# Sign changes of an eigenvalue recurrence counted on GpSimd instead of VectorE

**Profiler page.** How to read it: one execution, slowest core, us unless ns; L and a number is a source line. 1 busy time by engine, 2 the same in 40 slices (tenths; PEclk the granted TensorE clock), 3 DMA queues, 4 the chain that set the end, 5 groups by cost and what they waited for, 6 DMA issues and landing times. The chain is left out here.

```text
span 1937.9 us, 28647 instructions
## 1 busy us (share of the span) xinstructions
PE 1699.5 (88%) x7211; PEld 1053.9 (54%) x7211; DVE 1316.5 (68%) x5422; ACT 937.7 (48%) x2523; POOL 318.4 (16%) x732
## 2 busy tenths in 40 slices
PE   7999999946748788899678999999999767999998
PEld 3444667622223344223374777777767555666665
DVE  6777766678888888786668898882065575444444
ACT  3884766626433334332123666666666633333332
POOL 1222222200000000000021333333333001101100
PEclk9999997878878889899758999999999876999999
DMA  6000000000000000000100000000000000000000
GB/s 180 1 1 1 1 2 1 2 0 1 0 1 0 1 1 1 0 1 0 44 0 1 1 0 0 0 0 0 0 1 1 1 1 0 12 11 14 19 11 22
DMA packets 14558, 16.04 MB, mean 8 GB/s; under 512 B 1780, under 2 KB 11768, under 8 KB 13816
## 3 DMA queue, kind: packets, MB, share of 16 engines
q1 hardware_dynamic: 14456, 14.95, 2.9%
HBM read 10.75 MB, written 4.19 MB: 8 GB/s over the span
## 5 line engine op out<-in xcount | busy, mean ns | idle before, releaser
L1320 PE MATMUL psum<-wide,Wih 128*128 128x512 f32 (+1 forms) x504 | 324.5, 761 | 119.0 <-DVE win_o L1374 61.2
L1593 PEld LDWEIGHTS psum<-Whh,hT 128*128 128x128 f32 x2048 | 248.4, 192 | 61.7 <-issue 55.4
L1593 PE MATMUL psum<-Whh,hT 128*128 128x128 f32 x2048 | 249.3, 275 | 0.0
L1576 PE MATMUL psum<-wide,Wih 128*128 (+1 forms) x516 | 242.7, 593 | 1.0 <-PEq L1500 1.0
L1320 PEld LDWEIGHTS psum<-wide,Wih 128*128 128x128 f32 x504 | 103.8, 210 | 249.0 <-issue 101.5
L1624 ACT ACTIVATE scaled<-psum,weight 128x128 f32<-128x128 f32 x512 | 145.9, 369 | 125.4 <-PE psum L1593 125.4
L1645 POOL TENSOR_TENSOR total<-total,scaled 128x512 f32<-128x512 f32 x112 | 143.0, 1277 | 244.9 <-ACT scaled L1624 244.9
L232 PE MATMUL psum<-tab 128*128 128x512 f32 x320 | 179.2, 646 | 0.0
L1610 ACT ACTIVATE hT<-psum,b 128x512 f32<-128x512 f32 x258 | 167.7, 696 | 6.9 <-PE psum L1576 5.8
L1323 PE MATMUL psum<-win_o,Whh 128*128 128x512 f32 (+1 forms) x288 | 137.8, 561 | 0.0
L1323 PEld LDWEIGHTS psum<-win_o,Whh 128*128 128x128 f32 x288 | 60.9, 211 | 118.1 <-issue 118.1
(11 more groups left out here) (545 smaller groups left out, 3157.7 us busy)
## 6 DMA issues: line engine op xcount, KB each, us to landing
out<-x SPq DMA_DIRECT2D x16, 256.0 KB, 3.4
tab<-in_tables SPq DMA_DIRECT2D x1, 1378.5 KB, 6.4
Wih<-in_Wih SPq DMA_DIRECT2D x1, 1024.0 KB, 5.8
Whh<-in_Whh SPq DMA_DIRECT2D x1, 1024.0 KB, 8.8
Wih<-in_W SPq DMA_DIRECT2D x1, 1024.0 KB, 6.0
Whh<-in_W SPq DMA_DIRECT2D x1, 1024.0 KB, 8.0
L_gnn_Wg<-in_L_gnn_Wg SPq DMA_DIRECT2D x2, 64.0 KB, 5.2
L_gnn_W<-in_L_gnn_W SPq DMA_DIRECT2D x2, 64.0 KB, 3.2
```

The source lines that it names most:

```text
L1320: mm = T.matmul(bank[4 * j + gate][:, 0:cols], wih[:, w], at(p, batches, count, i * 2 + j, s), start=True, stop=s == 0)
L1576: T.matmul(bank[2 * (n % 2) + c][:, :], prm["W1"][:, e * HIDDEN + c * N:e * HIDDEN + (c + 1) * N], xnT[:, bass.ds(g, 1), :].rearrange("p a ...
L1593: mm = T.matmul(bank[4 + e % 2][:, at], hT[e % 2][c][:, at], prm["W2"][:, w:w + DIM], start=c == 0, stop=c == 1)
```

**Starting point.**

| what | value |
|---|---|
| time, median of 3 | 1938.47 us |
| the profiled execution: its own time, its span | 1939.65 us, 1937.9 us |
| busy over the span: PE, DVE, ACT, POOL | 88%, 68%, 48%, 16% |
| 427 to 940 us, busy: PE, DVE, ACT, POOL | 414.22, 411.36, 199.31, 0.00 us of 513 |
| the same stretch, granted TensorE clock | 0.89 |
| 805 to 900 us, busy: PE, DVE | 92.91, 79.16 us of 95; clock 0.96 |
| last instruction of the last pass (L556), start | 903.24 us |
| last window update (L1374), start and duration | 938.68 us, 1.06 us |
| GpSimd copy of 128x512 f32 (L1466), mean | 631 ns |
| VectorE add L776 of 16 elements, 8 times: shortest, median, longest | 174, 174, 1162 ns |

**Reference program.**

```python
def _L0_gnn_ref(x, adj, ...):
    ...
    for p in range(1, MAX_SKIP + 1):            # windows of 1 to 4 positions
        nw = Tv // p
        wins = h[:, :nw * p, :].reshape(Bv * nw, p, Hd)
        last = _lstm_last(Wih[p - 1], Whh[p - 1], bih[p - 1], bhh[p - 1], wins)
        idx = jnp.arange(nw) * p + (p - 1)
        h = h.at[:, idx, :].set(last.reshape(Bv, nw, Hd))
    return h

def _L1_gnn_ref(features, A, W1, b1, W2, b2):
    deg = jnp.sum(A, axis=0) + jnp.sum(A, axis=1) - jnp.diagonal(A)
    d_inv_sqrt = jnp.where(deg > 0, jax.lax.rsqrt(deg), 0.0)
    L = jnp.diag(deg) - A
    L_norm = d_inv_sqrt[:, None] * L * d_inv_sqrt[None, :]
    _, U = jnp.linalg.eigh(L_norm)
    agg = jnp.einsum('mn,bnd->bmd', U.T, features)
    h = jax.nn.relu(agg @ W1 + b1)
    out = h @ W2 + b2
    return jnp.einsum('nm,bmd->bnd', U, out)
```

**Patch.** After each segment VectorE raises a semaphore, `part_done`. GpSimd waits for it, compares the segment with zero, multiplies neighbouring signs (0.5 or -0.5 each), and adds the products over the 16 rows in four halvings, with a last scaling that turns the sum into the count. VectorE meanwhile goes on, and waits for the four counts of the pass (`part_counted`) only before the reduction that uses them. The counts on VectorE, twelve instructions a pass on halves of the lanes, are gone. The constants of `whole` and a `tick(2.5)` are set to match.

```diff
@@ -426,11 +426,11 @@
 
 
     sb = vsb
-    neg = sb("neg", [N, BSEG, SEGLEN + 2, M // 2], BF16)
-    chg = sb("chg", [N, BSEG, SEGLEN, M // 2], BF16)
+    neg = sb("neg", [N, SEGLEN + 2, M], BF16)
+    chg = sb("chg", [N, 2, SEGLEN, M], BF16)
     grid = sb("grid", [N, LEVELS, SHIFTS])
     gstep = sb("gstep", [N, LEVELS, SHIFTS])
-    below = chg[:].rearrange("p g j m -> p (g j m)")[:, 0:N * SHIFTS].rearrange("p (k s) -> p k s", s=SHIFTS)
+    below = chg[:].rearrange("p h j m -> p (h j m)")[:, 0:N * SHIFTS].rearrange("p (k s) -> p k s", s=SHIFTS)
     tally = sb("tally", [N, ALL])
     owned = [tally[:, 0:N]] + [sb(f"owned{lv}", [N, N])[:] for lv in range(1, LEVELS)]
     prod = sb("prod", [N, 2, M])
@@ -446,6 +446,22 @@
 
     tallied, located, placed = sem("tallied"), sem("located"), sem("placed")
 
+    part_done, part_counted, pool2 = sem("part_done"), sem("part_counted"), sem("pool2")
+
+    def sign_changes(g):
+
+        c = Chain(g, pool2)
+        for i in range(PASSES):
+            for seg in range(BSEG):
+                changed = chg[:, seg % 2]
+                g.wait_ge(part_done, i * BSEG + seg + 1)
+                c(G.tensor_scalar(neg[:], P[:, seg, :, :], 0.0, 0.5, ALU.is_lt, ALU.subtract))
+                c(G.tensor_tensor(changed, neg[:, 2:SEGLEN + 2, :], neg[:, 1:SEGLEN + 1, :], ALU.mult))
+                for n in (8, 4, 2, 1):
+                    c(G.tensor_tensor(changed[:, 0:n, :], changed[:, 0:n, :], changed[:, n:2 * n, :], ALU.add))
+                G.tensor_scalar(cnt[:, :, :, seg].rearrange("p l s -> p (l s)"), changed[:, 0, :], -2.0, SEGLEN / 2.0,
+                                ALU.mult, ALU.add).then_inc(part_counted, 1)
+
     def locate(pe):
 
         pe.wait_ge(tallied, 1)
@@ -461,7 +477,7 @@
         c = Chain(v, dve2)
         S_ = SHIFTS
         ROW, OTHER = 0.52, 0.31
-        whole = PASSES * (HALF * ROW + (44 + 2 * BSEG + 2 * (BSEG - 2)) * OTHER) + 14.0
+        whole = PASSES * (HALF * ROW + (32 + 2 * BSEG + 2 * (BSEG - 2)) * OTHER + 2.5) + 14.0
         spent = [0.0]
 
         def tick(us):
@@ -492,6 +508,8 @@
                                       coef[:, k, :, :, :].rearrange("p a l s -> p a (l s)"), ALU.mult))
                     c(V.scalar_tensor_tensor(P[:, seg, j + 2, :], prod[:, 0, :], TINY, prod[:, 1, :],
                                              ALU.add, ALU.add))
+                    if j == SEGLEN - 1:
+                        v.sem_inc(part_done, 1)
                     tick(ROW)
 
                 o(absolute(mag[:], P[:, seg, SEGLEN:SEGLEN + 2, :]))
@@ -516,14 +534,8 @@
             o(V.tensor_scalar(u[:, 4, 0:S_], u[:, 4, 0:S_], 0.0, -2.0, ALU.is_lt, ALU.mult))
             o(V.scalar_tensor_tensor(u[:, 7, 0:S_], u[:, 4, 0:S_], 1.0, u[:, 6, 0:S_], ALU.add, ALU.mult))
 
-            for half in range(2):
-                lanes = slice(half * M // 2, (half + 1) * M // 2)
-                o(V.tensor_scalar(neg[:], P[:, :, :, lanes], 0.0, None, ALU.is_lt))
-                o(V.tensor_tensor(chg[:], neg[:, :, 2:SEGLEN + 2, :], neg[:, :, 1:SEGLEN + 1, :], ALU.not_equal))
-                for n in (8, 4, 2):
-                    o(V.tensor_tensor(chg[:, :, 0:n, :], chg[:, :, 0:n, :], chg[:, :, n:2 * n, :], ALU.add))
-                o(V.tensor_tensor(cnt[:].rearrange("p l s g -> p g (l s)")[:, :, lanes],
-                                  chg[:, :, 0, :], chg[:, :, 1, :], ALU.add))
+            tick(2.5)
+            v.wait_ge(part_counted, (i + 1) * BSEG)
             o(V.tensor_reduce(csum[:], cnt[:], ROW_AXIS, ALU.add))
             o(V.tensor_tensor(c4[:, 0, :], csum[:, 0, :], csum[:, 1, :], ALU.add))
             o(V.tensor_tensor(c4[:, 0, :], c4[:, 0, :], u[:, 7, 0:S_], ALU.add))
@@ -564,6 +576,10 @@
             beside_until = beside_values(
                 block, lambda name, shape, dt=F32: beside.enter_context(nc.sbuf_tensor(name, shape, dt)),
                 locate, located_read)
+
+            @block.gpsimd
+            def _(g):
+                sign_changes(g)
 
             @block.vector
             def _(v):
```

**Estimate beforehand.** The prediction took VectorE's recurrence, followed by four window steps, to bound the stage. GpSimd's 138 us, less 25 us hidden and 45.5 us of removed counts, gave +67 us: 2005 us, range 1968 to 2045.

**Effect.** Run time went up by 4.4%.

The changed kernel takes 2023.2 us (median of 4 runs, 2018.68 to 2026.61) against 1936.55 us before (median of 4 runs; the 1938.47 us above is that of the first three): a ratio of 1.0443, with a 95% interval of 1.0416 to 1.047. It is slower by about 87 us.

A forecast was written before the change was run, and what follows sets the result against it.

The forecast's parts named there:

- What bounds the stage: Stage from 427 to 940 us: four window steps follow the recurrence, so it ends about 36 us after the recurrence does.
- The blocking: Recurrence and window updates: VectorE's two-input operations wait for GpSimd's instructions, so GpSimd's 138 us count as stolen from VectorE.
- Size of GpSimd's work: Counting on GpSimd: seven dependent instructions for each of 20 segments, about 6.9 us a segment, 138 us in all.
- the two-input part: GpSimd's count of each segment: product of 1024 elements 2.4 us, four adds 2.8 us.
- The one-input comparison: GpSimd's first instruction of each segment, 1152 elements: some 1.2 to 1.5 us, by the copy's 631 ns for 512.
- What overlaps: GpSimd's time in gaps between instructions and VectorE's waits for ScalarE and the last counts: some 25 us not stolen.
- 138, 25 and 45.5 us: GpSimd's time stolen from VectorE, the part falling into gaps and waits, and the counts removed from VectorE with their gaps.
- The other side: Engines overlap in this stage: 45.5 us come off, less about 4 us waiting per pass; about 1912 us; chance faster 0.06.

**Why the prediction was right in its direction and close in its size.**

The forecast was 2005 us with a range of 1968 to 2045; 2023.2 us was measured. The main cause of the loss: the two engines don't run side by side here. GpSimd's 189.5 us of counting stretched VectorE's two-input instructions by 131.2 us, while only 43.8 us of counts had been taken off VectorE; 131.2 - 43.8 is 87.4 us, with idle time unchanged, and the stage became 86.8 us longer.

- **What bounds the stage.** The forecast said that the window steps left over after the recurrence make the stage end about 36 us after it. They did: the last window update came 37 us after the end of the last pass (1025.6 against 988.5 us). So a longer recurrence costs its full length. This does not hold the other way round. With GpSimd only filling tiles, beside which VectorE's two-input instructions kept their times, VectorE's busy time fell by 40.4 us and its idle time, waits for ScalarE's window values above all, rose by 24; the kernel took 1926.8 us against 1936.7 before.
- **The blocking.** It was read from a single pair in a later stage: a VectorE add of 174 ns that took 1.16 us and ended with a GpSimd add. It held in all 20 segments: beside GpSimd's first instruction of 4.1 us one two-input instruction of VectorE grew by 3.2 to 3.6 us each time, and the one that follows a segment in VectorE's program took 3.15 us in the mean instead of 0.29. It is caused by GpSimd's work and not by the moved window updates: with the counts back on VectorE and those places kept the kernel took 1948.3 us, against 1936.7 before and 2023.2 with the change. And it grows with that work: a second, unawaited count of three segments of four added 139.6 us on GpSimd, 98.2 us to VectorE's busy time and 105 us to the kernel. The Trainium skill (SBUF — State Buffer, "SBUF: two separate sides") states that VectorE and GpSimd share a pair of ports under an exclusive lock, held for the whole instruction, and that VectorE needs it for two on-chip inputs only against a GpSimd instruction that reads. The traces agree in two cases: 3.88 us instead of 0.29 beside a reading instruction of 4.10 us, and 0.29 us unchanged beside fills. They disagree in a third, and the measurement decides: with a tensor-scalar instruction of 768 f32 elements and f32 output as GpSimd's first one, 2.9 us long and reading too, two-input instructions of VectorE ran beside it in their usual 0.29 us, and only 1.5 us were lost beside four of them. What sets that form apart stays open.
- **Size of GpSimd's work: mis-sized.** The forecast priced the two-input part at 5.2 us a segment, and it measured 5.0 us (2.17 + 1.23 + 0.76 + 0.49 + 0.38). The one-input comparison was priced from a copy at 1.2 to 1.5 us and measured 4.1 us: 20 times 2.7 us, 54 us too little. That is the step that failed. The run with other forms of it shows that a copy of the same tile does take 1.14 us, and that the tensor-scalar forms of that size took 3.5 to 4.2 us. The Trainium skill (GPSIMD Engine Reference, 4.1 Engine selection) calls one-input operations on GpSimd roughly line-rate; the copy's 1.0 ns an element agrees, the comparison's 3.6 does not, and the measurement decides.
- **What overlaps: mis-sized too.** 25 us of GpSimd's time were expected to cost nothing; it was 189.5 - 131.2 = 58 us. Little of that is what the forecast named: laid over each other in the trace, only 5 of GpSimd's 189.5 us fall on idle time of VectorE, 11 on its one-input instructions, which run on, and 10 on two-input ones that kept their time. The larger part is that a held instruction still does its own work in that time: beside 4.10 us of GpSimd `mag` grew by 3.59 us (3.88 - 0.29). This error has the opposite sign and hid most of the first: with 138, 25 and 45.5 us the sum was +67 us, with the measured 189.5, 58 and 44 it is +87.
- **The other side.** Had the engines overlapped, the forecast gave 1912 us. GpSimd's fills, which do overlap, gave 1926.8 us against 1936.7 before, a ratio of 0.9965 (0.9939 to 0.999). So even then the gain was about 10 us, since 24 of the 40 us saved turned into idle time before the window updates.

**What to carry to other kernels.**

Before work is moved from VectorE to GpSimd, look in the trace for a VectorE instruction with two inputs that starts beside a GpSimd one: if it ends with it, the move adds GpSimd's time to VectorE's instead of taking work away, and it can pay only where GpSimd's instructions fall into stretches in which VectorE is idle, or are of a form beside which the trace shows VectorE hardly held, as with the fills here. Look form by form: one reading form in these runs hardly held VectorE, the others did for nearly their whole time. Price GpSimd's instructions from rows of the same kind of instruction, not of a cheaper one with the same number of inputs. And where VectorE serves two programs, ask how much of a saving the second one's inputs will let through.

**What the runs showed of the hardware.**

- GpSimd's tensor-scalar instruction took 4.1 us for 1152 elements a partition (3.5 us with one operation instead of two), a copy of the same data 1.14 us. bf16 inputs made its two-input instructions no faster: 1232 ns for 512 elements, 1277 ns in f32.
- Whether a GpSimd instruction that reads holds VectorE's two-input instructions depends on its form: 768 f32 elements to f32 (2.9 us, tensor-scalar) cost them 1.5 us in four instances; 1152 f32 elements to bf16 (4.1 us, tensor-scalar) 3.2 to 3.6 us each time; a copy of 1152 f32 elements to bf16 (1.14 us) 0.98 us each time.
- Fills on GpSimd left VectorE's two-input instructions alone but not all of its one-input ones. The reciprocal of 64 elements kept its 0.55 us; the tensor-scalar instruction of 16 elements that took 169 to 176 ns in the kernel before (L516) took up to 1077 ns beside fills; its group in the run with the fills, five times (shortest/median/longest, then first and last start):

```profile
L530 DVE TENSOR_SCALAR u<-u x5: 174/337/1077, 500.7 to 872.9; 128x16 f32<-128x16 f32 x5
```
